# Down products of the second token half in two passes: five row tiles into four banks, then the sixth row tile

## The chip, the cores and the metric

The kernel runs on one core of a Trainium2 chip. The metric is device microseconds from the start to the end of one execution. Several executions are timed and the median is taken; one more execution is recorded by the hardware profiler. TensorE (PE in the rows, its weight loads PEld) multiplies matrices and writes its sums to PSUM, eight banks of 128 partitions by 512 floats. VectorE (DVE) and ScalarE (ACT) work element by element and read PSUM, GpSimd (POOL) works in the scratch memory alone, and SyncE (SP) issues the transfers. Engines run independently and wait for each other by semaphores. TensorE's clock has two levels, 1.2 and 2.4 GHz; the rows give the granted level as a share of 2.4 GHz (0.50 or 1.00).

## The reference

One block: a state-space mixer, a feed-forward, an attention and the same feed-forward once more, each behind a layer norm and added to the residual. 1024 tokens of 256 features. The part in question is the feed-forward, which runs twice with the same weights:

```python
def _ghost_linear(x, idx, lut):
    w = lut[idx]
    return jnp.einsum('bsh,oh->bso', x, w)
gate = _ghost_linear(x, gate_idx, lut)      # 688 x 256
up = _ghost_linear(x, up_idx, lut)          # 688 x 256
h = jax.nn.silu(gate) * up
return _ghost_linear(h, down_idx, lut)      # 256 x 688
...
x = x + _L0_ffn_ref(_layernorm(x, axis=-1), ...)
x = x + _L0_attn_b_ref(_layernorm(x, axis=-1), ...)
x = x + _L0_ffn_ref(_layernorm(x, axis=-1), ...)
return x
```

## The kernel before

Every 32-bit product is made of three matmuls on pairs of a high and a low part (`product`, L304 to L306: high by high, high by low, low by high, in whichever operand order). The semaphore counts that each engine waits for are written out by hand, and each engine runs its own list in program order.

The feed-forward (`pe_ffn`, `act_ffn`, `dve_ffn`, with f = 0 behind the mixer and f = 1 at the end of the kernel) splits the 1024 tokens into two halves of 512 and the 688 inner rows into FM = 6 row tiles, five of 128 rows and a last one of 48 (`MW`). A step k = 0 to 11 is one token half n and one row tile m. For each step:

- PE `gate_up(k)`: the gate and the up product, 12 matmuls of 512 columns, into two of the banks 0 to 5 (`f_slot(k)`; steps 0, 3, 6 and 9 use banks 4 and 5).
- ACT L1202: the tanh of the gate; DVE L1593 and L1599: the gate times its sigmoid, times the up product (`f_prod`, semaphore `f_mult`).
- ACT L1220: the high part of the result (`hid_hi`); DVE L1641 (`hid_low`): its low part (`hid_lo`). In DVE's list the low part of step k - 1 stands behind the two operations of step k, so the low part of step 10 comes behind the product of step 11, and that of step 11 follows it.

`down(i)` multiplies one token tile of 128 tokens (i = 0 to 7) with the down weights: 6 row tiles by 3 matmuls of 256 columns, 18 in all, the last three with 48 rows. It sums them in bank 6 or 7 and tells DVE, which adds the bank to the residual (L1585, semaphore `f_res`). Token tiles 0 to 3 follow step 7 of `gate_up`; token tiles 4 to 7 follow step 11, and before the first of them PE waits until `hid_lo` has counted all 12 steps:

```python
e.wait_ge(hid_lo, Q * f + (n + 1) * FM)
if i >= 2:
    e.wait_ge(f_res, NT * f + i - 1)
```

What follows the second half differs. For f = 0 DVE takes the layer norm's statistics behind tiles 5 and 7 (L1339, L1342), GpSimd the reciprocal root, and DVE writes the normed tiles (L1347). PE goes straight on with the attention's Q units: `unit(0)`, `unit(1)`, then the transposes of the normed tiles 4 and 5 (`turn_normed`, L584), two units more, the transposes of tiles 6 and 7, and so on; unit k writes bank k mod 6, and DVE empties it (L1652). With f = 0 the transposes of tiles 0 to 3 also stand right behind `gate_up(11)`, in banks 6 and 7, which ACT and DVE (L1365, semaphore `ln_lo`) empty. For f = 1 SP stores each finished token tile (L571, one transfer of 128 KB a tile), and the last store ends the kernel.

Of the kernel before, what the change touches and what calls it, by code (L numbers as in the profile page):

```python
# [16 lines left out]
ALU = mybir.AluOpType  # L17
# [35 lines left out]
def hybrid_block(  # L53
    nc, x, W_in, small, W_x, W_dt, W_out, Wq, Wk, Wv, Wo, bo, lut, indices, out,
):
    TOK, DM = x.shape
# [8 lines left out]
    NT = TOK // P  # L65
# [3 lines left out]
    FM = (INTER + P - 1) // P  # L69
# [4 lines left out]
    MW = [min(P, INTER - m * P) for m in range(FM)]  # L74

    with ExitStack() as ctx:
        sem = lambda name: ctx.enter_context(nc.semaphore(name))
        psum = ctx.enter_context(nc.psum_tensor("psum", [P, 8, BANK], F32))
# [30 lines left out]
        res = keep.tile("res", [P, NT, DM])  # L109
# [5 lines left out]
        def cursor(at, end=top):  # L115
# [83 lines left out]
        wdn = fw.pair("wdn", [P, FM, DM])  # L199
# [15 lines left out]
        first = ap_.at  # L215
# [6 lines left out]
        first = ap_.at  # L222
# [43 lines left out]
        ln_stats, ln_mv, ln_rstd, ln_xn, ln_turned, ln_hi, ln_lo = (  # L266
            sem(n) for n in ("ln_stats", "ln_mv", "ln_rstd", "ln_xn", "ln_turned", "ln_hi", "ln_lo"))
# [17 lines left out]
        gu_made, f_tanhed, f_gated, f_mult, hid_hi, hid_lo, dn_made, f_res = (  # L285
            sem(n) for n in ("gu_made", "f_tanhed", "f_gated", "f_mult", "hid_hi", "hid_lo", "dn_made", "f_res"))
# [13 lines left out]
        def product(e, acc, pairs, first=True, last=True):  # L300

            n = len(pairs)
            for i, ((wh, wl), (mh, ml)) in enumerate(pairs):
                e.matmul(acc, wh, mh, start=first and i == 0, stop=False)  # L304
                e.matmul(acc, wh, ml, start=False, stop=False)  # L305
                mm = e.matmul(acc, wl, mh, start=False, stop=last and i == n - 1)  # L306
            return mm

        def cut(pair, *ix):
            return tuple(t[ix] for t in pair)  # L310
# [81 lines left out]
        def wait_job_bank(e, job):  # L392

            before = loop_jobs[job_no[job] - 2] if job_no[job] >= 2 else first_units[-1]
            if isinstance(before, int):
                e.wait_ge(oT_lo, before + 1)
            else:
                e.wait_ge(unit_done, unit_no[before] + 1)

        def unit_bank(k):  # L400

            u = all_units[k]
            if u in job_no:
                return job_bank(u)
            if k < 2 * NH:
                return k % 6
            if k < len(first_units):
                return 4 + k % 4
            return last_units.index(u)

        def wait_unit_bank(e, k):
            if all_units[k] in job_no:
                wait_job_bank(e, all_units[k])
            elif k < len(first_units):
                free = max((j + 1 for j in range(k) if unit_bank(j) == unit_bank(k)), default=0)
                if free:
                    e.wait_ge(unit_done, free)
# [387 lines left out]
        def dtin_cut(n):  # L805
            return tuple(t[:, 0, n * BANK:(n + 1) * BANK] for t in dtin)

        def f_slot(k):

            return 2 * ((k + 2) % 3)  # L810

        def pe_ffn(e, f):
            Q = 2 * FM

            def gate_up(k):
                n, m = divmod(k, FM)
                if k >= 3:
                    e.wait_ge(f_mult, Q * f + k - 2)
                if m == 0:
                    e.wait_ge(ln_lo, 4 * (2 * f + 1) + 2 * n + 2)  # L820
                for g in range(2):
                    mm = product(e, psum[0:MW[m], f_slot(k) + g], [
                        (cut(wgu, slice(None), kt, slice(g * INTER + m * P, g * INTER + m * P + MW[m])),
                         cut(xnT, slice(None), kt, slice(n * BANK, (n + 1) * BANK))) for kt in range(KD)])
                mm.then_inc(gu_made, 1)

            def down(i):
                n = i // 4
                e.wait_ge(hid_lo, Q * f + (n + 1) * FM)
                if i >= 2:  # L830
                    e.wait_ge(f_res, NT * f + i - 1)
                mm = product(e, psum[:, 6 + i % 2, 0:DM], [
                    (cut(hid[n], slice(0, MW[m]), m, slice((i % 4) * P, (i % 4 + 1) * P)),
                     cut(wdn, slice(0, MW[m]), m, slice(None))) for m in range(FM)])
                mm.then_inc(dn_made, 1)

            e.wait_ge(ld["wgu"], 32 * (f + 1))
            for k in range(FM + 2):
                if f == 0 and k == 0:
                    e.wait_ge(scanned, 2 * CT * NS)  # L840
                if f == 0 and k in (1, 2):
                    e.wait_ge(inner_f, HB + 2 * k)
                gate_up(k)
                if f == 0 and k == 0:
                    turn_inner(e, 6)
                    turn_inner(e, 7)
                if f == 0 and k == 2:
                    for i in range(4, NT):
                        way_out(e, i)
                if f == 0 and k == 3:  # L850
                    turn_normed(e, 1, 2)
                    turn_normed(e, 1, 3)
            e.wait_ge(ld["wdn"], 64 * (f + 1))
            for i in range(4):
                down(i)
            for k in range(FM + 2, Q):
                gate_up(k)
                if f == 0 and k == Q - 1:
                    turn_normed(e, 2, 0)
                    turn_normed(e, 2, 1)  # L860
            for i in range(4, NT):
                if f == 0 and i < 6:
                    e.wait_ge(ln_lo, 8 + i - 3)
                down(i)

        def pe_attention(e):
            def unit(u):
# [712 lines left out]
        def dve_ffn(e, f):  # L1580
            Q = 2 * FM

            def down(i):
                e.wait_ge(dn_made, NT * f + i + 1)
                nc.vector.tensor_tensor(res[:, i], res[:, i], psum[:, 6 + i % 2, 0:DM], ALU.add).then_inc(f_res, 1)  # L1585

            for k in range(Q):
                n, m = divmod(k, FM)
                w = MW[m]
                e.wait_ge(f_tanhed, Q * f + k + 1)  # L1590
                if k >= 2:
                    e.wait_ge(f_mult, Q * f + k - 1)
                nc.vector.scalar_tensor_tensor(out=f_gate[k % 2][0:w], in0=f_tanh[k % 2][0:w], scalar=1.0,  # L1593
                                               in1=psum[0:w, f_slot(k)], op0=ALU.add,
                                               op1=ALU.mult).then_inc(f_gated, 1)
                e.wait_ge(f_gated, Q * f + k + 1)
                if k >= 2:
                    e.wait_ge(hid_lo, Q * f + k - 1)
                nc.vector.tensor_tensor(f_prod[k % 2][0:w], f_gate[k % 2][0:w], psum[0:w, f_slot(k) + 1],  # L1599
                                        ALU.mult).then_inc(f_mult, 1)  # L1600
                if k >= 1:
                    hid_low(e, f, k - 1)
                if k == FM + 1:
                    for i in range(4):
                        down(i)
                if f == 0 and k == 0:
                    inner_low(e, 6)
                    inner_low(e, 7)
                if f == 0 and k == 2:
                    for g in (2, 3):  # L1610
                        add_out(e, 2 * g)
                        add_out(e, 2 * g + 1)
                        ln_statistics(e, 1, g, lambda i: (res1, i + 1))
                    ln_normalise(e, 1, 2)
                    ln_normalise(e, 1, 3)
                if f == 0 and k == 4:
                    turned_low(e, 1, 2)
                    turned_low(e, 1, 3)
                if f == 0 and k == FM + 2:
                    for g in range(2):  # L1620
                        ln_statistics(e, 2, g, lambda i: (f_res, i + 1))
                    for g in range(2):
                        ln_normalise(e, 2, g)
            if f == 0:
                turned_low(e, 2, 0)
            hid_low(e, f, Q - 1)
            if f == 0:
                turned_low(e, 2, 1)
            for i in range(4, NT):
                down(i)  # L1630
                if f == 0 and i % 2:
                    ln_statistics(e, 2, i // 2, lambda i: (f_res, i + 1))
            if f == 0:
                ln_normalise(e, 2, 2)
                ln_normalise(e, 2, 3)
# [334 lines left out]
```

## Time and profile before

| | |
|---|---|
| median of three runs | 930.16 us (928.34, 930.16, 934.35) |
| profiled execution, its own time | 935.44 us |
| its span, first to last instruction | 933.6 us |
| busy: PE, DVE, ACT, POOL | 839.4, 666.5, 525.1, 463.6 us |
| mean granted TensorE clock | 0.963 of 2.4 GHz |

The profiled execution's time is 1.8 us longer than its span. Times in the rows count from the span's start. A span's place in the rows is where an instruction starts, the next column is how long it took; matmuls overlap, so their pace is the distance between starts.

### The profile page before, as it was taken

What the parts mean: (1) busy time and instruction counts of PE and PEld (TensorE: products, weight loads), DVE (VectorE), ACT (ScalarE), POOL (GpSimd) and SP (SyncE); (2) the same over time, 40 slices, a digit from 0 to 9 for tenths busy, and PEclk for the clock granted to TensorE, in tenths of its full rate; (3) what the DMA queues carried; (4) which work ended last, traced back from release to release, by engine and by line L of the source; (5) the groups of instructions that cost most, each with busy time, mean ns of one, the idle gap of its engine ahead of it and who ended that gap; (6) DMA issues with size and microseconds to landing.
All of it is one profiled execution on the core that took longest, in us unless ns stands there. A gap on an engine that the chain in (4) does not pass through costs nothing.

```text
span 933.6 us, 16428 instructions
## 1 busy us (share of the span) xinstructions
PE 839.4 (90%) x6072; PEld 724.6 (78%) x6072; DVE 666.5 (71%) x1137; ACT 525.1 (56%) x989; POOL 463.6 (50%) x508
## 2 busy tenths in 40 slices
PE   4879677877978998998899999999999999997997
PEld 3556566766866776887899999899999989996786
DVE  6897799998988655656666666666667666676642
ACT  6576888988876312205565656556565655563320
POOL 5230289987988241344546455554555646432000
PEclk9889799999989999999999999999999999999997
DMA  7434621111110120165111101111111011103000
GB/s 259 141 134 131 211 84 46 46 52 46 47 36 23 57 79 1 59 257 192 46 34 47 34 11 37 35 46 35 46 35 35 12 36 46 72 2 122 1 23 22
DMA packets 29549, 62.49 MB, mean 67 GB/s; under 512 B 2656, under 2 KB 15744, under 8 KB 28960
## 3 DMA queue, kind: packets, MB, share of 16 engines
q1 hardware_dynamic: 29472, 61.46, 19.4%
q8 instruction: 49, 0.80, 0.4%
q14 instruction: 28, 0.23, 0.1%
HBM read 47.66 MB, written 13.80 MB: 66 GB/s over the span
## 4 chain that ended last, share of the span: by engine, by line
PE 59%; DVE 6%; POOL 2%; ACT 2%; issue 2%; POOLq 0%; DVEq 0%; ACTq 0%
PE psum L304 18%; PE psum L305 17%; PE psum L306 17%; PE psum L929 6%; POOL weighted L1901 2%; DVE neg_max L1674 1%; PE psum L916 1%; DVE oT_lo L1695 1%; ACT probs L1248 1%; ACT oT_hi L1267 1%; DVE hid_lo L1641 1%; DVE f_tanh L1593 1%; DVE stats L1339 0%; DVE xn L1347 0%; DVE pT_lo L1689 0%
## 5 line engine op out<-in xcount | busy, mean ns | idle before, releaser
L1901 POOL TENSOR_TENSOR weighted<-states,rows 128x512 f32<-128x512 f32 x128 | 161.4, 1288 | 65.0 <-DVE states L1529 64.4
L1808 POOL TENSOR_SCALAR probs<-probs,row_inv 128x128 f32<-128x128 f32 (+7 forms) x128 | 96.3, 753 | 184.3 <-DVE row_inv L1681 184.1
L1261 ACT ACTIVATE pT_hi<-psum 128x512 fp32r<-128x512 f32 (+1 forms) x192 | 87.4, 490 | 104.6 <-PE psum L929 104.3
L694 PE MATMUL psum<-ident,scaledT 128*128 128x128 f32 x512 | 87.4, 297 | 34.0 <-DVE states L1529 28.6
L1689 DVE TENSOR_TENSOR pT_lo<-psum,pT_hi 128x512 fp32r<-128x512 f32 (+1 forms) x192 | 100.6, 551 | 11.6 <-ACT pT_hi L1261 10.4
L1248 ACT ACTIVATE probs<-psum,neg_max 128x128 f32<-128x128 f32 (+7 forms) x128 | 95.0, 742 | 21.6 <-DVE neg_max L1674 18.6
L1135 ACT ACTIVATE decay<-dt,aneg 128x512 f32<-128x512 f32 x128 | 91.5, 716 | 25.7 <-DVE states L1529 23.5
L694 PEld LDWEIGHTS psum<-ident,scaledT 128*128 128x128 f32 x512 | 60.2, 150 | 55.3 <-DVE states L1529 42.6
L1674 DVE TENSOR_REDUCE neg_max<-psum 128x1 f32<-128x128 f32 (+7 forms) x128 | 95.5, 747 | 9.3 <-PE psum L916 9.3
L929 PE MATMUL psum<-ident,probs 128*128 128x128 f32 x576 | 86.1, 276 | 6.5 <-DVE pT_lo L1689 5.7
L304 PE MATMUL psum<-pT_hi,v_hi 128*128 128x256 f32 x320 | 89.5, 280 | 1.6 <-DVE pT_lo L1689 1.6
L306 PE MATMUL psum<-pT_hi,v_lo 128*128 128x256 f32 x320 | 89.7, 280 | 0.0
L305 PE MATMUL psum<-pT_lo,v_hi 128*128 128x256 f32 x320 | 89.6, 280 | 0.0
L1151 ACT ACTIVATE scaledT<-dtuT,bct 128x512 f32<-128x512 f32 x124 | 87.7, 710 | 0.0
L699 PE MATMUL psum<-ident,weighted 128*128 128x128 f32 x512 | 80.8, 283 | 4.3 <-POOL weighted L1901 2.3
L1529 DVE TENSOR_TENSOR_SCAN states<-decay,carry,psum 128x512 f32<-128x512 f32 x64 | 77.3, 1262 | 3.8 <-issue 1.8
L1529 DVE TENSOR_TENSOR_SCAN states<-decay,psum 128x512 f32<-128x512 f32 x64 | 73.9, 1205 | 4.6 <-PE psum L694 2.1
L304 PE MATMUL psum<-kT_hi,q_hi 128*128 128x512 f32 (+1 forms) x192 | 68.8, 358 | 1.3 <-ACT probs L1248 1.3
L929 PEld LDWEIGHTS psum<-ident,probs 128*128 128x128 f32 x576 | 62.6, 142 | 7.6 <-issue 4.8
L699 PEld LDWEIGHTS psum<-ident,weighted 128*128 128x128 f32 x512 | 63.2, 147 | 6.0 <-POOL weighted L1901 3.9
L305 PE MATMUL psum<-kT_lo,q_hi 128*128 128x512 f32 (+1 forms) x192 | 66.3, 346 | 0.0
L306 PE MATMUL psum<-kT_hi,q_lo 128*128 128x512 f32 (+1 forms) x192 | 66.3, 345 | 0.0
(196 smaller groups left out, 2279.2 us busy)
## 6 DMA issues: line engine op xcount, KB each, us to landing
rows<-bc_dram SPq DMA_DIRECT2D x32, 256.0 KB, 3.1
xn<-q_dram SPq DMA_DIRECT2D x16, 512.0 KB, 4.2
idx<-in_indices SPq DMA_DIRECT2D x8, 688.0 KB, 4.8
wq_raw<-in_Wq SPq DMA_DIRECT2D x8, 512.0 KB, 3.9
q_dram<-qstage SPq DMA_DIRECT2D x1, 4096.0 KB, 13.2
q_dram<-qstage SPq DMA_DIRECT2D x1, 3072.0 KB, 13.0
wgu_hi<-wgu_dram SPq DMA_DIRECT2D x2, 1376.0 KB, 6.2
wgu_lo<-wgu_dram SPq DMA_DIRECT2D x2, 1376.0 KB, 7.8
```

Source lines behind the costliest of these rows:

```text
L304: e.matmul(acc, wh, mh, start=first and i == 0, stop=False)
L305: e.matmul(acc, wh, ml, start=False, stop=False)
L306: mm = e.matmul(acc, wl, mh, start=False, stop=last and i == n - 1)
L694: mm = e.transpose(drive[j % 2][:, k * P:(k + 1) * P], scaledT[s % 3][:, k, c * P:(c + 1) * P], ident[:])
L699: mm = e.matmul(psum[:, k, c * P:(c + 1) * P], src[:, k * P:(k + 1) * P], ident[:], start=first, stop=last, is_transpose=True)
L929: mm = e.transpose(psum[:, 4 + t % 2, (j - a) * P:(j - a + 1) * P], probs[n % 2][:, j * P:(j + 1) * P], ident[:])
L1248: nc.scalar.activation(probs[n % 2][:, 0:(i + 1) * P], psum[:, 2 * (n % 2):2 * (n % 2) + 2].rearrange("p a b -> p (a b)")[:, 0:(i + 1) * P ...
L1529: nc.vector.tensor_tensor_scan(state[c], decay[j % 3], drive[j % 2], start, ALU.mult, ALU.add).then_inc(scanned, 1)
L1674: nc.vector.tensor_reduce(neg_max[:, h, i:i + 1], psum[:, 2 * (n % 2):2 * (n % 2) + 2].rearrange("p a b -> p (a b)")[:, 0:(i + 1) * P], AX ...
L1689: nc.vector.tensor_tensor(dst[1], src, f32(dst[0]), ALU.subtract).then_inc(pT_lo, 1)
L1808: nc.gpsimd.tensor_scalar(pr, pr, row_inv[:, h, i:i + 1], 0.0, ALU.mult, ALU.add).then_inc(normed, 1)
L1901: nc.gpsimd.tensor_tensor(weighted[c], state[c], rows[s % 3][:], ALU.mult).then_inc(weighed, 1)
```

## The change

Only the second token half is touched (i = 4 to 7), in both feed-forwards. `down` gets the list of row tiles to sum. PE first runs row tiles 0 to 4 of all four token tiles, 15 matmuls each, into four banks (4, 5, 6 and 7 in place of 6 and 7 by turns), and then row tile 5 of all four, 3 matmuls each with 48 rows. The first pass waits for 11 counts of `hid_lo` in place of 12, the second for 12. The waits for the banks follow: banks 4 and 5 were last read for step 9 (`f_mult`), banks 6 and 7 for token tiles 2 and 3, and with f = 0 for the transposed tiles. Q units 4 and 5, which write banks 4 and 5, wait until DVE has added token tiles 4 and 5. DVE's additions read the new banks. The lists of ACT, DVE, POOL and SP keep their order, and the number of matmuls is the same.

```diff
+                if k in (4, 5):
+                    e.wait_ge(f_res, k + 1)
...
+        def down_bank(i):
+
+            return 6 + i % 2 if i < 4 else i
...
-            def down(i):
+            def down(i, tiles=range(FM)):
                 n = i // 4
-                e.wait_ge(hid_lo, Q * f + (n + 1) * FM)
-                if i >= 2:
-                    e.wait_ge(f_res, NT * f + i - 1)
-                mm = product(e, psum[:, 6 + i % 2, 0:DM], [
+                e.wait_ge(hid_lo, Q * f + n * FM + tiles[-1] + 1)
+                if tiles[0] == 0:
+                    if i in (2, 3):
+                        e.wait_ge(f_res, NT * f + i - 1)
+                    if i in (4, 5):
+                        e.wait_ge(f_mult, Q * f + Q - 2)
+                    if i in (6, 7):
+                        e.wait_ge(f_res, NT * f + i - 3)
+                        if f == 0:
+                            e.wait_ge(ln_lo, 8 + i - 5)
+                mm = product(e, psum[:, down_bank(i), 0:DM], [
                     (cut(hid[n], slice(0, MW[m]), m, slice((i % 4) * P, (i % 4 + 1) * P)),
-                     cut(wdn, slice(0, MW[m]), m, slice(None))) for m in range(FM)])
-                mm.then_inc(dn_made, 1)
+                     cut(wdn, slice(0, MW[m]), m, slice(None))) for m in tiles],
+                    first=tiles[0] == 0, last=tiles[-1] == FM - 1)
+                if tiles[-1] == FM - 1:
+                    mm.then_inc(dn_made, 1)
...
             for i in range(4, NT):
-                if f == 0 and i < 6:
-                    e.wait_ge(ln_lo, 8 + i - 3)
-                down(i)
+                down(i, range(FM - 1))
+            for i in range(4, NT):
+                down(i, (FM - 1,))
...
-                nc.vector.tensor_tensor(res[:, i], res[:, i], psum[:, 6 + i % 2, 0:DM], ALU.add).then_inc(f_res, 1)
+                nc.vector.tensor_tensor(res[:, i], res[:, i], psum[:, down_bank(i), 0:DM], ALU.add).then_inc(f_res, 1)
```

On PE in the last feed-forward (f = 1), from the end of row tile 4 of token tile 4 on: `wdn` are the down weights, `hid` the inner activations. Before:

```order
L306 MATMUL psum<-wdn_hi,hid_lo 128x256
L304 MATMUL psum<-wdn_hi,hid_hi 128x256
L305 MATMUL psum<-wdn_lo,hid_hi 128x256
L306 MATMUL psum<-wdn_hi,hid_lo 128x256
L304 MATMUL psum<-wdn_hi,hid_hi 128x256 [waits f_res,hid_lo]
L305 MATMUL psum<-wdn_lo,hid_hi 128x256
```

Rows two to four are row tile 5 (48 rows), and token tile 5 begins behind them. The same six places with the change:

```order
L306 MATMUL psum<-wdn_hi,hid_lo 128x256
L304 MATMUL psum<-wdn_hi,hid_hi 128x256 [waits f_mult,hid_lo]
L305 MATMUL psum<-wdn_lo,hid_hi 128x256
L306 MATMUL psum<-wdn_hi,hid_lo 128x256
L304 MATMUL psum<-wdn_hi,hid_hi 128x256
L305 MATMUL psum<-wdn_lo,hid_hi 128x256
```

Token tile 5 follows at once with its row tiles 0 and 1; row tile 5 of token tile 4 has moved behind the fifteenth matmul of token tile 7.

On PE at the end of the first feed-forward (f = 0), where the Q units (`wq`) begin. Before:

```order
L304 MATMUL psum<-wdn_hi,hid_hi 128x256
L305 MATMUL psum<-wdn_lo,hid_hi 128x256
L306 MATMUL psum<-wdn_hi,hid_lo 128x256
L304 MATMUL psum<-wdn_hi,hid_hi 128x256
L305 MATMUL psum<-wdn_lo,hid_hi 128x256
L306 MATMUL psum<-wdn_hi,hid_lo 128x256
L304 MATMUL psum<-xnT_hi,wq_hi 128x512 [waits wq_split,ln_lo]
```

These are row tiles 4 and 5 of token tile 7, then Q unit 0. With the change:

```order
L304 MATMUL psum<-wdn_hi,hid_hi 128x256 [waits hid_lo]
L305 MATMUL psum<-wdn_lo,hid_hi 128x256
L306 MATMUL psum<-wdn_hi,hid_lo 128x256
L304 MATMUL psum<-wdn_hi,hid_hi 128x256 [waits hid_lo]
L305 MATMUL psum<-wdn_lo,hid_hi 128x256
L306 MATMUL psum<-wdn_hi,hid_lo 128x256
L304 MATMUL psum<-xnT_hi,wq_hi 128x512 [waits wq_split,ln_lo]
```

Now the row tiles 5 of token tiles 6 and 7 stand there, behind those of token tiles 4 and 5, so four sums are finished within twelve matmuls.

## Rows read from the trace of the kernel before

**Rows 1.** The page's 40 slices of the span: granted TensorE clock in tenths

```profile
PEclk9889799999989999999999999999999999999997
```

**Rows 2.** Stretches: length, busy us of PE, PEld, DVE, ACT, POOL, clock, DMA

```profile
361.43:365.44 4.01, 3.98 (x18) 3.65 (x18) 0.53 (x1) 0.00 (x0) 0.00 (x0) 0.57 0.00 0
365.44:373.00 7.56, 7.56 (x56) 6.75 (x55) 2.14 (x7) 0.00 (x0) 0.88 (x2) 1.00 0.01 2
915.35:928.44 13.09, 13.09 (x54) 11.83 (x54) 0.84 (x2) 0.00 (x0) 0.00 (x0) 0.51 0.06 20
928.44:931.06 2.62, 2.58 (x19) 2.25 (x18) 0.42 (x2) 0.00 (x0) 0.00 (x0) 1.00 0.15 50
446.80:450.30 3.50, 3.07 (x15) 3.10 (x16) 2.53 (x8) 2.34 (x6) 2.28 (x2) 0.51 0.02 5
```

**Rows 3.** Timeline, f = 1, between step 11 and token tile 4

```profile
911.47 0.40 PE L306 MATMUL psum<-xnT_hi,wgu_lo 128*48 128x512 f32 x1
...
913.84 1.45 DVE L1641 SCALAR_TENSOR_TENSOR hid_lo<-f_prod,hid_hi 128x512 fp32r<-128x512 f32 x2
...
915.35 0.58 PE L304 MATMUL psum<-wdn_hi,hid_hi 128*128 128x256 f32 x1 [3.48 <-DVE hid_lo L1641]
```

**Rows 4.** Timeline, f = 0, between the transposes and token tile 4

```profile
356.10 1.03 PE L584 MATMUL psum<-ident,xn 128*128 128x128 f32 x8
...
359.48 0.68 DVE L1641 SCALAR_TENSOR_TENSOR hid_lo<-f_prod,hid_hi 128x512 fp32r<-128x512 f32 x1
...
361.46 0.52 PE L304 MATMUL psum<-wdn_hi,hid_hi 128*128 128x256 f32 x1 [4.33 <-DVE xnT_lo L1365]
```

**Rows 5.** Timeline, f = 1: second and fifteenth matmul of token tile 4; first of tile 5

```profile
915.73 0.41 PE L305 MATMUL psum<-wdn_lo,hid_hi 128*128 128x256 f32 x1
...
918.50 0.41 PE L306 MATMUL psum<-wdn_hi,hid_lo 128*128 128x256 f32 x1
...
919.78 0.58 PE L304 MATMUL psum<-wdn_hi,hid_hi 128*128 128x256 f32 x1
```

**Rows 6.** The same of token tiles 5 and 6, f = 0, and the sixteenth matmul

```profile
365.67 0.28 PE L305 MATMUL psum<-wdn_lo,hid_hi 128*128 128x256 f32 x1
...
367.21 0.28 PE L306 MATMUL psum<-wdn_hi,hid_lo 128*128 128x256 f32 x1
...
367.41 0.38 PE L304 MATMUL psum<-wdn_hi,hid_hi 48*128 48x256 f32 x1
...
367.96 0.39 PE L304 MATMUL psum<-wdn_hi,hid_hi 128*128 128x256 f32 x1
```

**Rows 7.** Timeline, f = 0, from token tile 7's end to the first transposes

```profile
373.00 0.50 PE L304 MATMUL psum<-xnT_hi,wq_hi 128*128 128x512 f32 x1
373.11 0.42 DVE L1585 TENSOR_TENSOR res<-res,psum 128x256 f32<-128x256 f32 x1 [2.10 <-PE psum L306]
...
373.44 0.75 DVE L1339 BATCH_NORM_STATS2 stats<-res 128x6 f32<-128x256 f32 x2
...
374.33 0.70 DVE L1347 TENSOR_SCALAR xn<-res,mean_var,rstd 128x256 f32<-128x256 f32 x2
...
375.87 0.60 PE L584 MATMUL psum<-ident,xn 128*128 128x128 f32 x4
```

**Rows 8.** Timeline, in the attention: a shorter idle stretch of PE

```profile
447.23 1.09 PE L929 MATMUL psum<-ident,probs 128*128 128x128 f32 x4 [2.28 <-DVE pT_lo L1689]
```

**Rows 9.** Timeline, the last token tile's end

```profile
930.75 0.28 PE L306 MATMUL psum<-wdn_hi,hid_lo 48*128 48x256 f32 x1
931.06 0.42 DVE L1585 TENSOR_TENSOR res<-res,psum 128x256 f32<-128x256 f32 x1 [2.09 <-PE psum L306]
```

**Rows 10.** Transfers: count, KB each, median us from issue to landing

```profile
xn<-q_dram SPq DMA_DIRECT2D x16, 512.0 KB, 4.2
...
q_dram<-qstage SPq DMA_DIRECT2D x1, 1024.0 KB, 4.1
out_x<-res SPq DMA_DIRECT2D x8, 128.0 KB, 1.7
```

## The prediction

> **What bounds the kernel now.** I began with the granted clock over the span [rows 1]: TensorE is at full clock nearly everywhere, and the last slice has a seven. The mean of 0.963 means a share of 2 x 0.037 of the span at half clock, 68 us of 933.6. Then I went to the two places that the change touches. In both, PE stands still before the second token half's down products, because DVE finishes the inner activations later than PE has finished the gate and up products: 3.48 us behind step 11 with f = 1 [rows 3], 4.33 us behind the transposes with f = 0 [rows 4]. Nothing else of PE's is ready there, so the wait counts in full. After the wait comes what costs more: the stretches [rows 2] show the matmuls that follow at a clock of 0.57 (one token tile, f = 0) and 0.51 (three token tiles, f = 1), and then at 1.00. So from the end of `gate_up` on, the limit is a wait for DVE, then PE at half clock, then PE. For f = 1 the end of that is the end of the kernel but for one addition and one store [rows 9, 10]; for f = 0 PE goes straight on with the Q units [rows 7].
>
> **The start.** DVE writes the low parts of steps 10 and 11 as a pair of 1.45 us from 913.84 on [rows 3]; the first half is done at 914.57, and PE, which before began 0.06 us behind the end of the pair, can begin at 914.63 in place of 915.35: 0.7 us. So the wait shrinks only to about 2.75 us, since the product of step 11 stands ahead of both low parts in DVE's list. For f = 0 the low part of step 10 is done at 359.48 + 0.68 = 360.16 and a transposed tile stands between it and the next; PE can begin at 360.2 in place of 361.4: 1.2 us [rows 4]. By the time the second pass begins, sixty matmuls later, the missing low part has long been there. Together **-1.9 us**. The other new waits (`f_mult` of step 9, `f_res` of tiles 2 and 3, and `ln_lo` for tiles 6 and 7) ask for work that is done before or within the first two token tiles; behind a wait of PE stands everything that PE does, but none of them comes last.
>
> **The 48-row matmuls.** At full clock matmuls two to fifteen of a token tile start 1.54 us apart over 13 steps, 0.1185 us each; between the fifteenth and the sixteenth (the first with 48 rows) lie 0.20 us [rows 6]. Three token tiles take 7.56 us [rows 2], 2.52 each, of which 18 x 0.1185 = 2.13 are pace, so the change to 48 rows and back costs 0.39. Four times before, once now: 3 x 0.39 = 1.17 us in each feed-forward, **-2.3 us** in both. I take it that 48-row matmuls of one token tile follow those of another at the pace; the nearest rows are the 128-row ones, which do. If each of them paid a switch, 3 x 0.39 would be back, so the bounds are 0 and -2.3.
>
> **The clock.** At half clock the pace is 2.77 / 13 = 0.213 us [rows 5]. What half clock cost before: f = 1, 13.09 - 3 x 2.52 = 5.53 us; f = 0, 4.01 - 2.52 = 1.49 us [rows 2]; 7.0 in all. Will the clock still fall? The waits that remain are about 2.75 and 3.1 us (357.13 to 360.2); the nearest row is one of 2.28 us in the attention [rows 8], and the clock behind it was 0.51 [rows 2]. So I count a fall in both. How long does it last? With f = 0 the clock was back within fifteen 128-row matmuls that ran with no other work between them. With f = 1 it was not back after the first such fifteen, which were followed by three with 48 rows, nor after the second, and it came back around the third. After the change sixty 128-row matmuls follow each other and nothing with 48 rows lies between. I take the f = 0 case for both: fifteen matmuls at half clock, 15 x (0.213 - 0.1185) = 1.42 us each, 2.8 in all; the bounds are 0 (no fall) and twice that. Net **-4.2 us**, between -7.0 and -1.3.
>
> **The ends.** Four sums are now finished within twelve matmuls, so DVE's additions come in a bunch. *f = 0:* let E be where Q unit 0 starts. Before, the last addition started at E + 0.11 and the normed tiles 4 and 5 were written by E + 2.0; the transposes stood at E + 2.87 behind two Q units [rows 7]. With the change the addition of tile 4 can start at E + 0.11 - 9 x 0.1185 = E - 0.96. From there DVE's list is add, add, statistics of a pair, add, add, statistics of a pair, normed pair; an add takes 0.33, statistics with aggregates 0.89 (373.44 to 374.33), a normed pair about 0.72 [rows 7]: -0.96 + 4 x 0.33 + 2 x 0.89 + 0.72 = E + 2.86. That is just hidden by the two Q units, so I count **+0.1**; each delay on DVE's chain beyond it stalls PE in full. Two Q units more cover the second pair, and the new `f_res` waits of Q units 4 and 5 ask for additions that are done by then. *f = 1:* the additions take 0.33 each and three matmuls 0.36, so the last one starts as far behind PE's end as before, 0.31 us [rows 9]. But the four stores now follow each other 0.36 us apart on SP. A store of 128 KB lands in 1.7 us, a load of 512 KB in 4.2 and a store of 1024 KB in 4.1 [rows 10]: another 128 KB costs between (4.1 - 1.7) / 7 = 0.34 and (4.2 - 1.7) / 3 = 0.83 us, so the last store is late by 0 to 3 x (0.83 - 0.36) = 1.4 us. The row that is a store is the nearer one; **+0.3**. The Trainium skill (PSUM — Partial Sum Buffer, Summary: rules for kernel authors) speaks against this part: it says to empty PSUM promptly, and the change holds four banks until the end; by the rows above that rule costs 0.1, and by the rule taken in earnest it is the rival of the late layer norm below. The Trainium skill (DMA: Bandwidth & Descriptors, Anatomy of one DMA) gives about 2.0 us of fixed cost and bytes over 436 GB/s for a transfer, most of the fixed part being the receipt; the 1.7 us of the row is already under that, and by its estimate of 0.3 us for 128 KB the bunch would cost nothing in place of 0.3.
>
> **The sum.** -1.9 - 2.3 - 4.2 + 0.1 + 0.3 = -8.0 us. The profiled execution's own time is 935.44, so that one would take 927.4. The median of the runs shown is 5.3 us lower, and the question is whether the runs save that in the very stretches that the change cuts. Of the 68 us at half clock the two stretches hold some 3.4 + 12.8 (from the clocks 0.57 and 0.51), a quarter. And they are one short and one long case of the same thing, so they don't look unusual together: another run may have the long one in the other place. I therefore take the full sum against the median: 930.16 - 8.0 = **922.2 us**.
>
> **The rivals.**
> *No fall of the clock.* The waits are 0.7 and 1.2 us shorter; if that keeps the clock up, 2.8 us more are gone: 919.4. Against it stands the fall behind 2.28 us. 0.12.
> *The clock gives less.* Either the runs of the median had short half-clock stretches already, as the 5.3 us would allow at most (930.16 - 8.0 + 5.3 = 927.4), or the clock stays low as long as before whatever the matmuls are (-1.9 - 2.3 + 0.4 = -3.8, so 926.4). For it: the runs spread over 6 us, about what the half-clock stretches are worth. 0.20.
> *A late layer norm.* With 0.1 us between each two of the ten steps of DVE's chain, the normed tiles of f = 0 come 1.0 us later than counted, and PE stalls before the transposes: 923.2. 0.07.
> *Slower: the clock stays low through all 72 matmuls.* For it: with f = 1 two times fifteen 128-row matmuls did not raise it. Then f = 0 takes 72 x 0.213 + 0.6 for the switches (4.43 - 18 x 0.213 from [rows 5]) = 15.9 us in place of 4.01 + 7.56 = 11.6, f = 1 15.9 in place of 13.09 + 2.52 = 15.6; with the starts and ends +3.2 us, 933.4, and up to 938.7 where the median's stretches were short. It decides from (8.0 + 2.8) / 0.0945 = 115 of the 144 matmuls at half clock on, or from some 58 if the median had short ones. Against it: f = 0, where fifteen sufficed. 0.05.
>
> **How the numbers follow.** The forecast has 0.56, with some 919.5 to 925.5 as its own spread. About 1%, 9.3 us, is what a measurement of this kernel can tell from no change, so faster begins below 920.9: a third of the forecast's cases (a shorter fall in one place, longer stretches before in the other) and nearly all of the first rival, 0.31 together. Slower by over 1% is only the end of the last rival, 0.02. The range reaches from 917.5 (no fall, and the short case before was the lucky one) to 928 (the second rival's end).
>
> **What would show it.** In the changed kernel's trace: PE's wait behind step 11 is near 2.75 us with f = 1 and 3.1 with f = 0, ended by the low part of step 10; the sixty matmuls pass with one change to 48 rows behind them; half clock lasts for 15 to 30 of them in each feed-forward; the transposes of tiles 4 and 5 wait at most 0.2 us; the last store lands about 2 us after the last addition. The prediction is wrong if the clock behaves as before, or if PE waits anew before the transposes.

## The result, and the profile after

The change makes the kernel faster by about one per cent: 924.66 us median of 11 runs (920.04 to 929.09) against 934.48 us of the kernel before, also of 11 (927.5 to 937.42); the ratio is 0.9897 with a 95% interval of 0.9871 to 0.9923, some 9.6 us. The forecast was 922.2 us in a range of 917.5 to 928. The three runs that were shown ahead of the change, with a median of 930.16, lay low among what the kernel before does.

The profiled execution with the change took 927.75 us (span 926.0) against 935.44 before: -7.7 us. The page's line of the granted clock, to set beside [rows 1]:

```profile
PEclk9999799999989999999999999999999999999899
```

The two stretches of PE from the first down product of the second half to what follows it (length, busy us of PE, PEld, DVE, ACT and POOL with the number of instructions, granted clock, DMA):

```profile
359.39:369.81 10.42, 10.42 (x72) 10.15 (x72) 2.70 (x6) 0.01 (x1) 0.00 (x0) 0.84 0.01 2
912.44:922.95 10.51, 10.50 (x72) 10.16 (x72) 1.71 (x4) 0.01 (x1) 0.00 (x0) 0.84 0.00 0
```

Before, the same 72 matmuls took 4.01 + 7.56 = 11.57 us with f = 0 and 13.09 + 2.62 = 15.71 us with f = 1 [rows 2]. Half clock now holds for 2 x 0.16 of each stretch, some 3.3 us, where it held for 3.4 and some 12.8 us.

The starts, in the timeline of f = 1 and then of f = 0 (start, duration, engine, line; in brackets the idle time ahead of it and what ended it):

```profile
911.71 1.45 DVE L1656 SCALAR_TENSOR_TENSOR hid_lo<-f_prod,hid_hi 128x512 fp32r<-128x512 f32 x2
...
912.44 0.58 PE L304 MATMUL psum<-wdn_hi,hid_hi 128*128 128x256 f32 x1 [2.71 <-DVE hid_lo L1656]
```

```profile
359.39 0.49 PE L304 MATMUL psum<-wdn_hi,hid_hi 128*128 128x256 f32 x1 [3.07 <-DVE hid_lo L1656]
```

With f = 1 PE begins in the middle of DVE's pair of low parts, not behind it. The waits are 2.71 and 3.07 us; before they were 3.48 and 4.33 [rows 3, 4].

The end of f = 0 on PE, from the sixtieth matmul on (the last of 128 rows, the first two of 48, the last of 48, and Q unit 0):

```profile
368.00 0.28 PE L306 MATMUL psum<-wdn_hi,hid_lo 128*128 128x256 f32 x1
368.20 0.38 PE L304 MATMUL psum<-wdn_hi,hid_hi 48*128 48x256 f32 x1
368.42 0.28 PE L305 MATMUL psum<-wdn_lo,hid_hi 48*128 48x256 f32 x1
...
369.61 0.28 PE L306 MATMUL psum<-wdn_hi,hid_lo 48*128 48x256 f32 x1
369.81 0.50 PE L304 MATMUL psum<-xnT_hi,wq_hi 128*128 128x512 f32 x1
```

There is one change to 48 rows, 0.20 us, as long as each of them was before [rows 6]; the first 48-row matmul takes 0.22 us until the next starts, and from there on they follow each other at the usual pace, 0.119 us (368.42 to 369.61 over ten of them).

DVE behind it, and the first transposes of the next layer norm, the counterpart of [rows 7]:

```profile
368.86 0.78 DVE L1600 TENSOR_TENSOR res<-res,psum 128x256 f32<-128x256 f32 x2 [7.72 <-PE psum L306]
...
370.43 0.72 DVE L1600 TENSOR_TENSOR res<-res,psum 128x256 f32<-128x256 f32 x2
...
371.95 0.71 DVE L1362 TENSOR_SCALAR xn<-res,mean_var,rstd 128x256 f32<-128x256 f32 x2
```

```profile
372.71 0.66 PE L586 MATMUL psum<-ident,xn 128*128 128x128 f32 x4
```

The transposes start 2.90 us behind Q unit 0; before it was 2.87. DVE has written the normed tiles 4 and 5 at 372.66, 2.85 us behind Q unit 0, just in time. The bunched additions cost PE 0.03 us.

The kernel's end, to compare with [rows 9]:

```profile
921.92 1.48 DVE L1600 TENSOR_TENSOR res<-res,psum 128x256 f32<-128x256 f32 x4 [8.76 <-PE psum L306]
...
922.37 1.79 SPq L573 DMA_DIRECT2D out_x<-res  x4
...
922.67 0.27 PE L306 MATMUL psum<-wdn_hi,hid_lo 48*128 48x256 f32 x1
```

From the end of PE's last matmul (922.95) to the end of the span (926.0) it is 3.0 us, before it was 2.6 (931.03 to 933.6): the four stores in a row cost 0.4 us. Most of it lies on SP: its four issues take 1.79 us, 0.45 each, while the additions come 0.35 apart, so the last issue starts at 923.7, 0.3 behind the end of the last addition (923.40); before, it was 0.03 behind (931.51 against 931.48). A store itself landed in 1.7 to 1.9 us, as before.

Where the 7.7 us of the two profiled executions went: from the end of PE's work ahead of the wait to Q unit 0, 15.9 us became 13.5 (356.32 to 369.81); from there in f = 1 to the end of the span, 21.8 us became 16.3 (909.74 to 926.0). That is -7.9 us, and the rest of the kernel, which the change leaves alone, differs by 0.2.

### The profile page after: what moved, and what is told of

Read it like the earlier page. It is cut to its first block, busy times and chain, and to the rows that moved or that the text cites. A ratio compares the mean times of both kernels' runs of the same rounds, so it can differ in the third digit from the quotient of the medians.

```text
span 926.0 us, 16428 instructions
## 1 busy us (share of the span) xinstructions
PE 832.8 (90%) x6072; PEld 721.2 (78%) x6072; DVE 666.2 (72%) x1137; ACT 524.5 (57%) x989; POOL 463.8 (50%) x508
## 4 chain that ended last, share of the span: by engine, by line
PE 59%; DVE 6%; POOL 2%; ACT 2%; issue 2%; POOLq 0%; DVEq 0%; ACTq 0%
PE psum L304 17%; PE psum L305 17%; PE psum L306 17%; PE psum L944 6%; POOL weighted L1916 2%; DVE neg_max L1689 1%; PE psum L931 1%; DVE oT_lo L1710 1%; ACT probs L1263 1%; ACT oT_hi L1282 1%; DVE hid_lo L1656 1%; DVE f_tanh L1608 1%; DVE stats L1354 0%; DVE xn L1362 0%; PE psum L586 0%
```

## The experiments

Theory: the time lies in the clock that falls while PE waits, and in how soon the matmuls behind the wait bring it back; the start and the changes of rows are worth their 2.0 and 2.3 us. Rivals: the shorter wait alone, or the 48-row matmuls alone, or luck of one profile.

**The early start taken back.** The change, but the first pass asks for all twelve low parts:

```diff
-                e.wait_ge(hid_lo, Q * f + n * FM + tiles[-1] + 1)
+                e.wait_ge(hid_lo, Q * f + (n + 1) * FM)
```

> The change, but the first pass waits for all twelve low parts, as before; nothing is left out. My theory: the earlier start is worth its 0.7 + 1.2 us and no more, the clock falls behind the longer wait just as behind the shorter one and is back after 15 to 30 of the 128-row matmuls; some 2 us slower than the change, 6 to 8 us faster than before. Rival: the shorter wait is what keeps the half-clock stretch short; then the stretches are as long as before (one token tile and three token tiles), and the time is within 4 us of before.

928.94 us (12 runs, 925.48 to 932.49), ratio to before 0.9965 (0.994 to 0.999). The two stretches of 72 matmuls:

```profile
358.92:369.16 10.24, 10.24 (x72) 9.97 (x72) 1.49 (x4) 0.00 (x0) 0.00 (x0) 0.85 0.01 2
910.16:920.66 10.50, 10.50 (x72) 10.17 (x72) 1.01 (x3) 0.00 (x0) 0.00 (x0) 0.84 0.00 0
```

The waits before them:

```profile
358.92 0.58 PE L304 MATMUL psum<-wdn_hi,hid_hi 128*128 128x256 f32 x1 [4.28 <-DVE hid_lo L1656]
...
910.16 0.39 PE L304 MATMUL psum<-wdn_hi,hid_hi 128*128 128x256 f32 x1 [3.49 <-DVE hid_lo L1656]
```

The waits were 4.28 and 3.49 us, as before, and yet the stretches are those of the change, with half clock for about 3 us each. So in this execution the short half-clock stretches came without a shorter wait, and the tails (wait and stretch together) differ from those of the change by the starts alone (14.52 + 13.99 against 13.49 + 13.21 us: 1.8).

But this execution is the fastest of its twelve (925.48 us) and has the highest mean clock of them, 0.979. Over all twelve the mean granted clock is 0.9702, over the eleven of the change 0.9755, over those of the kernel before 0.9679 here. Twice the missing share times the span makes that 55, 45 and 60 us at half clock in a whole execution. So with the long wait most of the half clock remains. By the ratio the kernel gained only 3.3 us on before, not 6 to 8. By the medians it is 4.3 us behind the change, by the ratios 6.4, give or take 3.4: the theory that the earlier start is worth its 1.9 us and no more does not hold. Each us at half clock holds 1 - 0.1185 / 0.213 = 0.44 us that full clock would save, so the ten more cost 4.4 us by estimate; with the 1.8 of the starts that makes 6.2. The rival is right in part: the shorter wait helps the clock too.

**Each token tile finished before the next.** The change's early start and its banks, in the old order:

```diff
                 down(i, range(FM - 1))
-            for i in range(4, NT):
                 down(i, (FM - 1,))
```

> The change with its early start and its four banks, but each token tile's 48-row matmuls stand behind its own fifteen again; nothing is left out. My theory: the 48-row matmuls between the fifteens are what kept the clock low; in at least one of the two feed-forwards the half-clock stretch lasts two token tiles or more, and the time is 1.5 to 4 us under before. Rival (the shorter wait shortens the half-clock stretch): both stretches last about one token tile, and the time is 2.5 us above the change (2.3 for six changes of rows in each feed-forward), 7 us under before.

928.55 us (12 runs, 926.82 to 930.47), ratio 0.9957 (0.9935 to 0.9979).

```profile
358.47:371.45 12.98, 12.98 (x72) 11.55 (x72) 3.89 (x10) 0.01 (x1) 0.88 (x2) 0.74 0.01 1
912.52:924.14 11.62, 11.62 (x72) 10.39 (x72) 1.95 (x4) 0.01 (x1) 0.00 (x0) 0.85 0.10 34
```

Half clock for 2 x 0.26 x 12.98 = 6.7 us in one place and 3.5 in the other. That is neither the two token tiles of my theory nor the rival's one in both, and the time, 3.9 us above the change, lies between the two forecasts (by the ratio it is 4.0 us under before). This run alone does not decide.

**No 48-row matmuls.** The kernel before, with the fifth row tile again in place of the sixth for token tiles 4 to 7:

```diff
-                     cut(wdn, slice(0, MW[m]), m, slice(None))) for m in range(FM)])
+                     cut(wdn, slice(0, MW[m]), m, slice(None)))
+                    for m in (range(FM) if i < 4 else (0, 1, 2, 3, 4, 4))])
```

> The kernel before, but for token tiles 4 to 7 the sixth row tile is the fifth one again with all its 128 rows, so the down products of the second half are not the reference's; waits, banks, order and number of matmuls are those of before. My theory: with no 48-row matmuls the clock is back after 15 to 30 matmuls in both feed-forwards although PE waits as long as before; 4 us from the clock and 2.7 us from fourteen changes of rows, so 6 to 7 us under before. Rival (the length of the wait decides): the stretch of f = 1 lasts three token tiles again, and the time is 2 to 3 us under before.

928.85 us (12 runs, 925.16 to 930.49), ratio 0.9959 (0.9932 to 0.9986).

```profile
361.51:372.84 11.33, 11.33 (x72) 11.33 (x73) 2.64 (x8) 0.00 (x0) 0.88 (x2) 0.73 0.01 1
914.47:925.98 11.51, 11.50 (x72) 11.29 (x72) 1.26 (x3) 0.00 (x0) 0.00 (x0) 0.73 0.10 34
```

Half clock for some 6.2 us in both, about 28 matmuls: within the 15 to 30 of my theory, not the rival's three token tiles. The whole gain on before is 3.8 us by the ratio, less than the 6 to 7 that I wrote down: over the twelve runs half clock fell only from 60 to 54 us of a whole execution, so taking the 48-row matmuls away does not bring the clock back by itself.

**Three passes.** The change taken a step further:

```diff
-                down(i, range(FM - 1))
-            for i in range(4, NT):
-                down(i, (FM - 1,))
+                down(i, range(FM - 2))
+            for m in (FM - 2, FM - 1):
+                for i in range(4, NT):
+                    down(i, (m,))
```

> The change taken further, nothing left out: a first pass over row tiles 0 to 3, a second over row tile 4, a third over row tile 5, so the first pass asks for the low part of step 9 alone. My theory: with f = 1 PE no longer waits at all (2.7 us) and the clock does not fall (1.4 us); with f = 0 the wait shrinks from 3.1 to some 1.1 us, too short for the clock to fall (1.4 us), but the first products into banks 6 and 7 then wait up to 1.3 us for the transposed tiles; 6 us under the change, 917 to 920. Rival: the clock falls even so, 2.8 us more; or the wait comes back at the second pass because DVE is late there.

918.62 us (6 runs, 915.52 to 919.71), ratio 0.9858 (0.983 to 0.9885). The starts on PE in f = 0 and in f = 1, and then the two stretches:

```profile
357.25 0.38 PE L304 MATMUL psum<-wdn_hi,hid_hi 128*128 128x256 f32 x1 [1.17 <-DVE hid_lo L1657]
...
904.57 0.39 PE L304 MATMUL psum<-wdn_hi,hid_hi 128*128 128x256 f32 x1
```

```profile
357.25:366.15 8.90, 8.90 (x73) 8.63 (x73) 4.57 (x9) 1.61 (x4) 0.00 (x0) 1.00 0.01 2
904.57:913.54 8.97, 8.97 (x73) 8.64 (x72) 3.66 (x7) 1.74 (x3) 0.00 (x0) 1.00 0.00 0
```

The wait is gone with f = 1 and 1.17 us with f = 0, the clock is full throughout. The stall of up to 1.3 us for banks 6 and 7 that I had expected did not come: the stretch of f = 0 is the shorter one. It is the fastest version here.

The next four ran together, on another chip than the last four.

**The change once more.**

> The change itself once more, beside the next three on the same chip. Each feed-forward's tail from the last gate and up matmul (or transpose) to the first matmul behind the down products took 13.5 and 13.2 us in the first profile; my theory: within 1.5 us of that again, since sixty 128-row matmuls bring the clock back within 30 of them; 924 to 926 us. Rival (the short half-clock stretches of the first profile were luck): one of the tails takes 15 us or more.

924.59 us (6 runs, 922.14 to 927.32), ratio 0.9898 (0.9861 to 0.9936).

```profile
909.23 0.39 PE L304 MATMUL psum<-wdn_hi,hid_hi 128*128 128x256 f32 x1 [2.71 <-DVE hid_lo L1656]
```

```profile
360.15:370.57 10.42, 10.42 (x72) 10.16 (x72) 2.69 (x6) 0.01 (x1) 0.00 (x0) 0.84 0.01 2
909.23:918.21 8.98, 8.98 (x72) 8.64 (x72) 1.71 (x4) 0.00 (x1) 0.00 (x0) 1.00 0.00 0
```

With f = 0 all is as in the first profile. With f = 1 the clock did not fall at all, behind the same wait of 2.71 us; the stretch is 1.5 us shorter for it (8.98 against 10.51), a hair more than the 1.5 that I had allowed, on the good side. So 2.7 us are a wait behind which the clock sometimes falls.

**The wait filled.** The kernel before, with twelve matmuls ahead of token tile 4 whose sums nobody reads:

```diff
+            e.wait_ge(f_mult, Q * f + Q - 2)
+            for r in range(2):
+                product(e, psum[:, 4], [
+                    (cut(wgu, slice(None), kt, slice(0, P)), cut(xnT, slice(None), kt, slice(BANK, 2 * BANK)))
+                    for kt in range(KD)])
             for i in range(4, NT):
                 if f == 0 and i < 6:
                     e.wait_ge(ln_lo, 8 + i - 3)
                 down(i)
```

> The kernel before with twelve extra matmuls of 512 columns in each wait before token tile 4, written to bank 4, which nobody reads then; nothing is left out. They take 2.8 us of the 3.5 and 4.3 us. My theory: the cost before lay in the clock that fell during the wait; with the filling it stays up, all four token tiles run at 2.5 us each with their 48-row matmuls, and the kernel is 6 to 9 us under before although PE has more to do. Rival (the 48-row matmuls and their order are what the clock answers to): it falls within the token tiles all the same, and the time is that of before or more.

927.11 us (11 runs, 925.84 to 930.3), ratio 0.9929 (0.9905 to 0.9953).

```profile
914.79 0.39 PE L304 MATMUL psum<-wdn_hi,hid_hi 128*128 128x256 f32 x1 [0.71 <-DVE hid_lo L1646]
```

```profile
361.60:371.64 10.04, 10.04 (x73) 8.97 (x73) 2.64 (x8) 0.00 (x0) 0.88 (x2) 1.00 0.01 2
914.79:924.92 10.13, 10.13 (x72) 8.99 (x72) 1.27 (x3) 0.00 (x0) 0.00 (x0) 1.00 0.11 39
```

PE has more to do, starts the down products no earlier, runs them in the old order, and the kernel is 6.6 us faster by the ratio: the old order at full clock takes 10.04 and 10.13 us where it took 11.54 and 15.68. That is the cost of the fall by itself, and in this profile the 48-row matmuls brought none about. Nor does it hang on this one execution, the slowest of the eleven: over all eleven half clock holds for 44 us of a whole execution, against 60 of the kernel before beside it. Against the three passes it also gives the price of the rows: 10.04 - 8.90 = 1.14 and 10.13 - 8.97 = 1.16 us.

**The three passes once more.**

> The version in three passes (row tiles 0 to 3, then 4, then 5; nothing left out) once more, beside the change. Its first profile had no half clock in either tail. My theory: that holds again, since no wait of over 1.2 us is left, and it is 7 us under the change, 917 to 919 us. Rival (chance of the first profile): a fall in one tail, 1.4 us each.

918.87 us (6 runs, 915.18 to 921.98), ratio 0.983 (0.9789 to 0.9872), 5.7 us under the change beside it.

```profile
356.28:365.18 8.90, 8.90 (x72) 8.64 (x72) 4.57 (x9) 1.62 (x4) 0.00 (x0) 1.00 0.01 2
905.06:914.03 8.97, 8.97 (x73) 8.64 (x72) 3.67 (x7) 1.75 (x3) 0.00 (x0) 1.00 0.00 0
```

The same as the first time, with no fall.

**The kernel before once more.**

> The kernel before once more, for a second profile of its tails. My theory: half clock lasts for 15 to 60 of the 72 matmuls in each place and not always for as many in the same place: the tails take 15.5 to 21 us each. Rival (the short stretch belongs to f = 0 and the long one to f = 1): 15.9 and 19.2 us again.

936.18 us (8 runs, 930.88 to 939.03), ratio 1.0025 (0.9992 to 1.0058).

```profile
360.43:375.87 15.44, 15.44 (x73) 13.92 (x73) 2.64 (x8) 0.00 (x0) 0.88 (x2) 0.60 0.00 1
917.89:930.99 13.10, 13.10 (x72) 11.61 (x72) 1.26 (x3) 0.00 (x0) 0.00 (x0) 0.74 0.09 30
```

This time the long stretch at half clock is the one of f = 0 (12.4 us) and the shorter one that of f = 1 (6.8). So the length changes from one execution to the next and does not belong to the place.

Half clock (twice the missing share of the clock times the length) in the two stretches of all profiles, in us. The last column is the same for a whole execution, from the clock and span of every run, as a mean (the standard errors are 1.2 to 3.6):

| kernel | f = 0 | f = 1 | 48 rows among the others | wait | whole execution (runs) |
|---|---|---|---|---|---|
| before | 3.4 | 12.8 | yes | 4.3 and 3.5 | 60 (51, beside the others) |
| before, again | 12.4 | 6.8 | yes | 4.3 and 3.5 | 67 (8) |
| tile by tile | 6.7 | 3.5 | yes | 3.1 and 2.7 | 52 (12) |
| no 48 rows | 6.1 | 6.2 | none | 4.3 and 3.5 | 54 (12) |
| first pass waits for all | 3.1 | 3.4 | behind | 4.3 and 3.5 | 55 (12) |
| the change | 3.3 | 3.4 | behind | 3.1 and 2.7 | 45 (11) |
| the change, again | 3.3 | 0 | behind | 3.1 and 2.7 | 46 (6) |
| wait filled | 0 | 0 | yes | 1.5 and 0.7 | 44 (11) |
| three passes, twice | 0 | 0 | behind | 1.2 and 0 | 42 and 43 (6 each) |

The kernels whose profiles have no half clock in the two places still have 42 to 44 us elsewhere. If that is the same in all of them, the two places hold on average some 17 us before, 12 where the first pass waits for all, 11 without 48-row matmuls, 9 tile by tile and 2 to 3 with the change (estimates). The kernel before has 60 in one set of runs and 67 in another, so a few us more or less say nothing. What stands clear of that is that the change, with a shorter wait and another order, takes away 14 to 15 us, where the shorter wait alone takes 8 and the order alone 5. Neither rival, the wait alone or the 48-row matmuls alone, accounts for the change; that the order alone does anything is barely clear of the errors.

That the clock falls because of the wait is shown, by the filled wait and by the three passes. Why the order counts is not shown. In the profiles, stretches of over 7 us at half clock came only where 48-row matmuls stand among the others, in two of six; elsewhere in none of eight, one of which had no fall. Six against eight of a thing that varies is a sign, not a proof.

## Why the prediction was right

- **The start.** -1.9 us were counted; the waits shrank by 0.77 and 1.26, 2.0 us, ended by the low part of step 10 as foreseen.
- **The 48-row matmuls.** -1.17 us in each feed-forward were counted; 1.14 and 1.16 were measured at full clock (filled wait against three passes). The bet that 48-row matmuls of several token tiles follow each other at the pace held.
- **The clock.** -4.2 us net were counted, with 7.0 before and 2.8 after. This term was too small, and it is the one that makes the difference. Against 10.04 and 10.13 us at full clock, the first profile of before (11.54 and 15.68 us in the same bounds) lost 1.5 and 5.6 us and the second 5.4 and 3.0: 7.1 and 8.4 in all. After, against 8.90 and 8.97, it was 1.5 and 1.5, and in the second profile 1.5 and 0. So the net was -4.0 in the first pair of profiles and -6.8 in the second; over all runs the change has 15 us less half clock in a whole execution, at 0.44 an estimate of -6.6. That the clock would still fall in both places was the f = 0 case of the forecast; the rival without a fall came true in one of the four tails profiled, in f = 1. The reason given for the short stretches, that nothing with 48 rows lies between, is half of it: with the same order behind the long wait, half clock holds for 55 us of a whole execution, not 45. The prediction priced the start and the clock apart, and the runs show that the start bears on the clock.
- **The ends.** +0.1 for the layer norm was 0.03, with the normed tiles written at E + 2.85 where E + 2.86 was counted. +0.3 for the stores was 0.4, but for another reason, so the size is luck: the prediction let the transfers queue, and the trace shows SP issuing them 0.45 us apart and each landing in 1.7 to 1.9 us as before. The store's end came 2.6 us behind the last addition, not 2. The fixed cost of 2.0 us that the prediction takes from the Trainium skill (DMA: Bandwidth & Descriptors, Anatomy of one DMA) is given there for transfers that GpSimd issues; those here are SyncE's.
- **The sum.** -8.0 was counted against the profiled execution, and -7.7 came. Against the runs the change is worth some 9.6 us (7.2 to 12.1): -2.0 - 2.3 + 0.4 and a clock term of -4.0 to -6.8 make -7.9 to -10.7.
- **The base.** The forecast took the full sum from a median of 930.16. With more runs that median is 934.5, so the base was 4.3 us too low and the gain 1.6 too small, and that the two errors partly cancelled in 922.2 against 924.66 is luck. The argument that the two half-clock stretches of the profile were one short and one long case of the same thing was borne out by the second profile of before (12.4 us with f = 0, 6.8 with f = 1).
- **The slower rival** asked for half clock through 115 of 144 matmuls; the change had about 16 in each place (3.4 us at 0.213).

## What to carry to other kernels

A wait of a few microseconds on TensorE can cost as much behind it as in it, when the clock falls: here 7.1 and 8.4 us in two executions, behind 7.8 us of waiting. Look for work that needs only what is already there, since a shorter wait here gave back more than its own length, and split a sum by its inner rows so that the last piece alone waits for the late engine; how many pieces it takes is read from when each piece's input lands. Rows of unequal height are best run together at the end, so that their change is paid once. And read the granted clock of every run beside the one profile: here one profile showed the fastest of twelve executions, and half clock in it was 39 us where the mean of the twelve was 55.

## What the runs showed of the hardware

The clock does not follow one length of wait: it fell behind 2.71 us in one execution and not in the next, and not behind 1.17 us. Nor does it fall at once. In the second profile of before, the matmuls started again at 917.89 and soon ran at the full pace, 0.12 us apart, and the half pace, 0.21, began only after a microsecond of them:

```profile
917.89 0.39 PE L304 MATMUL psum<-wdn_hi,hid_hi 128*128 128x256 f32 x1 [3.49 <-DVE hid_lo L1641]
918.11 0.29 PE L305 MATMUL psum<-wdn_lo,hid_hi 128*128 128x256 f32 x1
918.24 0.28 PE L306 MATMUL psum<-wdn_hi,hid_lo 128*128 128x256 f32 x1
...
919.12 0.42 PE L304 MATMUL psum<-wdn_hi,hid_hi 128*128 128x256 f32 x1
919.33 0.42 PE L305 MATMUL psum<-wdn_lo,hid_hi 128*128 128x256 f32 x1
```

A second surprise is the spread: the same kernel took 927.5 to 937.42 us, and two of its executions put the long stretch at half clock in different places.
